# A mixture-of-experts kernel on one core: where the selection steps, the rounding of the expert weights and the gelus are placed

### Which function is being tuned?

```python
def attn(X):
    A1, A2 = Q1 @ K1.T * scaling, Q2 @ K2.T * scaling
    O = (softmax(A1) - lam * softmax(A2)) @ V
    O = O / sqrt(mean(O * O) + EPS) * rms_scale * (1.0 - LAMBDA_INIT)
    return O @ Wo.T                      # heads side by side

def ffn(x):
    probs = softmax(x @ gate_w)          # B x T x E
    top_p, top_idx = top_k(probs.T, 256) # for each batch and expert
    y = gelu(x[top_idx] @ w1) @ w2 * top_p
    return zeros.at[top_idx].add(y)

x = layernorm(X + attn(X))
out = layernorm(x + ffn(x))
```

### What was edited?

Within the attention slots, the normalisation of the gates, their repetition and the late selection steps of batch 0 move ahead of the second `at_low` and `row_max` on VectorE; the scan of the ties gets a slot of its own, and the indices are made one slot later in the order. The votes are bf16 matmuls. Four raw weight buffers replace two; ScalarE rounds the weights of experts 0 to 3 only, all of them earlier, and GpSimd those of experts 4 to 7. The gelu that `g_lo` is subtracted from is written back into its PSUM bank, so the bank is refilled only once `g_lo` is made. In the search of batch 1, eleven FFN halves are spread over the eight levels in place of eight, and two more (in place of one) over the ties. Two jobs in place of three are scattered ahead of the gathers of batch 1, and more gathers of batch 0 come ahead of the weights.

```diff
@@ -51,6 +51,8 @@
     HOTS = 4
+    RAWS = 4
+    LAST = [1, 2, 3, 5, 6, 8, 9, 11]
     assert LEVELS * LB == 32 and REP == 16 and E * TB == NC and CT == 2 and FT == 4 and NCH == 2
@@ -74,13 +76,14 @@
     G_GATE = 89
-    G_EXP, G_NORM, G_REP = 90, 91, 92
+    G_EXP = 90
     G_ROWS = (95, 99)
...
     G_VOTES = [102 + 2 * lv for lv in range(LEVELS)]
-    G_TIES, G_LIM, G_OFF, G_BD, G_TOK = 117, 119, 121, 122, 123
+    G_TIES, G_LIM, G_OFF, G_TOK = 117, 119, 121, 123
     G_CUM = (123, 124)
     G_GATHER = 126
+    M_NORM, M_REP, M_SCAN, M_CHOOSE, M_PICK, M_SPREAD, M_IDX = 91, 92, 118, 120, 122, 123, (125, 126)
     WINDOW = [G_GATE, *G_VOTES, G_LIM, G_OFF, G_TOK]
@@ -187,10 +190,9 @@
         w_lo = [w_part(q_lo, at_lo, e) for e in range(E)]
-        raws = [a.rearrange("p (w f c) -> p w f c", w=2, f=FT) for a in (raw_a[:, :], attn[:, 0, :])]
+        raws = [a.rearrange("p (w f c) -> p w f c", w=2, f=FT) for a in (raw_a[:, :], *(attn[:, n, :] for n in (0, 2, 3)))]
         g_hi, g_lo = ([t[:, 1].rearrange("p k n -> p (k n)")[:, n * FT * CAP:(n + 1) * FT * CAP].rearrange(
             "p (f c) -> p f c", c=CAP) for n in range(2)] for t in (at_hi, at_lo))
-        gelu = [attn[:, 2 + n, :].rearrange("p (f c) -> p f c", c=CAP) for n in range(2)]
         xs_hi, xs_lo = ([xk_part(t, 0)[:, n * CAP:(n + 1) * CAP] for n in range(2)] for t in (xk_hi, xk_lo))
@@ -231,6 +233,7 @@
         tri = sb("tri", [P, P])
+        grp_b = sb("grp_b", [P, P], BF16)
         part = sb("part", [P, 1], I32)
@@ -427,19 +430,18 @@
             w2_v = w2.rearrange("e (f p) c -> e p f c", p=P)
-            sp.wait_ge(scores_ready, 2 * TILES)
             for e in range(E):
-                if e == 1:
-                    sp.wait_ge(t_ready, 250)
-                if e > 1:
-                    sp.wait_ge(w_split, 2 * (e - 1))
-                if e == E // 2:
+                if 0 < e < RAWS:
+                    sp.wait_ge(t_ready, (250, 254, 256)[e - 1])
+                if e >= RAWS:
+                    sp.wait_ge(w_split, 2 * (e - RAWS + 1))
+                if e == E - 2:
                     store_x1(1)
...
                     load_vals(1)
-                sp.dma_start(raws[e % 2][:, 0], w1_v[e]).then_inc(w_in[e % 2], 16)
-                sp.dma_start(raws[e % 2][:, 1], w2_v[e]).then_inc(w_in[e % 2], 16)
+                sp.dma_start(raws[e % RAWS][:, 0], w1_v[e]).then_inc(w_in[e % RAWS], 16)
+                sp.dma_start(raws[e % RAWS][:, 1], w2_v[e]).then_inc(w_in[e % RAWS], 16)
             for n in range(2):
@@ -614,12 +616,21 @@
+            def w_round(e):
+
+                pool.wait_ge(w_in[e % RAWS], 32 * (e // RAWS + 1))
+                pool.wait_ge(w_hi_done, 2 * e)
+                if e == E // 2:
+                    pool.wait_ge(u_ready, 31)
+                for w in range(2):
+                    pool.tensor_copy(w_hi[e][:, w], raws[e % RAWS][:, w]).then_inc(w_hi_done, 1)
+
             def w_lower(e):
...
                     pool.wait_ge(w_hi_done, 2 * e + w + 1)
-                    pool.tensor_tensor(w_lo[e][:, w], raws[e % 2][:, w], w_hi[e][:, w].bitcast(F32),
+                    pool.tensor_tensor(w_lo[e][:, w], raws[e % RAWS][:, w], w_hi[e][:, w].bitcast(F32),
                                        ALU.subtract).then_inc(w_split, 1)
@@ -647,26 +658,33 @@
             wl_part(STEPS - 1)
-            for n in range(2, 6):
+            for n in range(2, 7):
                 gather_rows(n // CT, n % CT)
-            for t in range(END, TILES, GT):
-                norm_end(t)
+            norm_end(END)
+            for n in range(7, 9):
+                gather_rows(n // CT, n % CT)
+            norm_end(END + GT)
+            norm_end(END + 2 * GT)
             ln_pows(1, 0)
             ln_pows(1, 1)
+            gather_rows(4, 1)
             pool.wait_ge(gate_step, 11)
             for e in range(2, E):
+                if e >= RAWS:
+                    w_round(e)
                 w_lower(e)
-                for n in range(6 + 2 * (e - 2), min(6 + 2 * (e - 1), 2 * E)):
-                    gather_rows(n // CT, n % CT)
+                if e % 2 == 1:
+                    for k in range(CT):
+                        gather_rows(5 + (e - 3) // 2, k)
             pool.wait_ge(w_split, 2 * E)
             pool.iota(tok_row, pattern=[[1, N]], base=0, channel_multiplier=0).then_inc(row_ready, 1)
-            for q in range(3):
+            for q in range(2):
                 scatter(q)
...
                     gather_rows(q, k)
-            for q in range(3, E):
+            for q in range(2, E):
                 scatter(q)
@@ -764,10 +782,8 @@
                     if w == 0:
-                        act.wait_ge(w_in[e % 2], 32 * (e // 2 + 1))
-                        if e == E // 2:
-                            act.wait_ge(u_ready, 31)
-                    act.activation(w_hi[e][:, w], raws[e % 2][:, w], ACT.Copy).then_inc(w_hi_done, 1)
+                        act.wait_ge(w_in[e], 32)
+                    act.activation(w_hi[e][:, w], raws[e][:, w], ACT.Copy).then_inc(w_hi_done, 1)
@@ -779,9 +795,9 @@
                 if y == 2:
-                    act.wait_ge(w_split, 2 * (E - 1))
+                    act.wait_ge(w_split, 2 * (RAWS + 1))
                 if y == 6:
-                    act.wait_ge(idx_ready, CT * B)
+                    act.wait_ge(hit_ready, LEVELS * B)
                 for k in range(CT):
@@ -801,12 +817,11 @@
                     f = slice(2 * half, 2 * half + 2)
-                    src = up_ps[half].rearrange("p (f c) -> p f c", c=CAP)
                     act.wait_ge(up_ready, n + 1)
-                    need(act, g_split, n - 3)
-                    act.activation(gelu[q % 2][:, f, :], src, ACT.Gelu).then_inc(gelu_ready, 1)
                     need(act, down_ready, q - 1)
-                    act.activation(g_hi[q % 2][:, f, :], src, ACT.Gelu).then_inc(g_hi_done, 1)
+                    act.activation(g_hi[q % 2][:, f, :], up_ps[half].rearrange("p (f c) -> p f c", c=CAP),
+                                   ACT.Gelu).then_inc(g_hi_done, 1)
+                    act.activation(up_ps[half], up_ps[half], ACT.Gelu).then_inc(gelu_ready, 1)
@@ -869,26 +884,23 @@
             w_round(1)
+            w_round(2)
             u_high(31)
...
             xs_round(0)
+            w_round(3)
             gate_exps(1)
...
             rows_copy(1, 1)
-            ffn(0)
-            w_round(2)
-            for n in range(1, 9):
+            for n in range(LAST[LEVELS - 1] + 2):
                 ffn(n)
-                if n % 2 == 1:
-                    w_round(3 + n // 2)
-            w_round(7)
             signs(1, 0)
             signs(1, 1)
-            for n in range(9, 2 * JOBS + 3):
+            for n in range(LAST[LEVELS - 1] + 2, 2 * JOBS + 3):
                 ffn(n)
@@ -1174,6 +1187,9 @@
                                   accum_out=n_eq[:, :]).then_inc(tie_step, 1)
+
+            def ties_scan(b):
+
                 dve.wait_ge(tie_step, 11 * b + 2)
@@ -1260,8 +1276,8 @@
                     dve.wait_ge(g_hi_done, n + 1)
-                    dve.tensor_tensor(g_lo[q % 2][:, f, :], gelu[q % 2][:, f, :], g_hi[q % 2][:, f, :].bitcast(F32),
-                                      ALU.subtract).then_inc(g_split, 1)
+                    dve.tensor_tensor(g_lo[q % 2][:, f, :], up_ps[half].rearrange("p (f c) -> p f c", c=CAP),
+                                      g_hi[q % 2][:, f, :].bitcast(F32), ALU.subtract).then_inc(g_split, 1)
@@ -1300,6 +1316,20 @@
                     u_low(r // GT)
+                if G == M_NORM:
+                    gate_norm(0)
+                if G == M_REP:
+                    gate_rep(0)
+                if G == M_SCAN:
+                    ties_scan(0)
+                if G == M_CHOOSE:
+                    ties_choose(0)
+                if G == M_PICK:
+                    ties_pick(0)
+                if G == M_SPREAD:
+                    ties_spread(0)
+                if G in M_IDX:
+                    indices(0, M_IDX.index(G))
                 if exists(G - LAG_T2):
@@ -1322,10 +1352,6 @@
                     ln_sums()
-                if G == G_NORM:
-                    gate_norm(0)
-                if G == G_REP:
-                    gate_rep(0)
                 if G in [G_COUNT, *G_VOTES[:-1]]:
@@ -1333,14 +1359,6 @@
                     ties_count(0)
-                if G == G_LIM:
-                    ties_choose(0)
-                if G == G_OFF:
-                    ties_pick(0)
-                if G == G_BD:
-                    ties_spread(0)
-                if G - 1 in G_CUM:
-                    indices(0, G_CUM.index(G - 1))
@@ -1378,20 +1396,24 @@
                 level_base(1, lv)
-                ffn(lv)
+                for n in range(LAST[lv - 1] if lv else 0, LAST[lv]):
+                    ffn(n)
                 level_step(1, lv)
+            last = LAST[LEVELS - 1]
             ties_count(1)
-            ffn(8)
+            ties_scan(1)
```

(25 more changed lines are left out.)

### What does the profiler show before the change?

The page is one execution under the profiler, slowest core; times in us unless marked ns, Lnnn a source line. Parts: engine busy times, 40 slices in busy tenths (PEclk is TensorE's granted clock), DMA queues, the critical chain, the costliest instruction groups (busy, mean ns, idle before and its releaser), DMA issues.

```text
span 951.7 us, 15079 instructions
## 1 busy us (share of the span) xinstructions
PE 883.0 (93%) x4670; PEld 745.3 (78%) x4672; DVE 722.7 (76%) x1208; ACT 751.7 (79%) x1462; POOL 640.2 (67%) x1023
## 2 busy tenths in 40 slices
PE   6899999999999999999999999999999999756595
PEld 4578888888888888888888878888887777656584
DVE  6777777777777777777777787799998884794386
ACT  4888888888888888888888888888888786655353
POOL 3766767676777777767678666767676666488821
PEclk9999999999999999999999999999999999777798
DMA  5000100000100000100001000101000002142221
GB/s 161 2 28 1 29 1 28 1 29 1 29 1 28 1 29 1 29 1 28 1 29 45 23 7 2 31 1 29 1 18 1 18 4 82 51 116 38 44 56 45
DMA packets 42271, 25.44 MB, mean 27 GB/s; under 512 B 5408, under 2 KB 40256, under 8 KB 42192
## 3 DMA queue, kind: packets, MB, share of 16 engines
q1 hardware_dynamic: 38864, 21.20, 7.7%
q0 software_dynamic: 3328, 3.28, 2.2%
HBM read 20.14 MB, written 4.33 MB: 26 GB/s over the span
## 4 chain that ended last, share of the span: by engine, by line
PE 78%; DVE 7%; issue 4%; ACT 4%; POOL 3%; another core or an unknown queue 1%; DMA 1%; SPq 0%; POOLq 0%; DVEq 0%; ACTq 0%
PE t_ps L1461 11%; PE ring_b L1426 6%; PE ring_b L1424 6%; PE ring_a L1424 6%; PE ring_a L1426 6%; PE ring_b L1425 6%; PE ring_a L1425 6%; PE u_ps L1424 6%; PE u_ps L1426 5%; PE u_ps L1425 5%; PE o_ps L1424 2%; PE o_ps L1425 2%; PE o_ps L1426 2%; DVE negmax L962 2%
## 5 line engine op out<-in xcount | busy, mean ns | idle before, releaser
L585 POOL TENSOR_TENSOR attn<-prob 128x1024 f32<-128x1024 f32 x128 | 308.1, 2407 | 187.5 <-ACT prob L723 179.0
L969 DVE TENSOR_TENSOR at_lo<-t_ps,at_hi 128x512 fp32r<-128x512 f32 x253 | 173.7, 687 | 91.7 <-ACT at_hi L706 91.7
L962 DVE TENSOR_REDUCE negmax<-ring_a 128x1 f32<-128x1024 f32 x128 | 156.6, 1223 | 61.5 <-PE ring_a L1426 59.7
L706 ACT ACTIVATE at_hi<-t_ps 128x512 fp32r<-128x512 f32 x253 | 151.3, 598 | 49.2 <-PE t_ps L1461 48.3
L1461 PE MATMUL t_ps<-ident,attn 128*128 128x128 f32 x1012 | 152.7, 273 | 10.1 <-DVE at_lo L969 9.9
L962 DVE TENSOR_REDUCE negmax<-ring_b 128x1 f32<-128x1024 f32 x128 | 156.0, 1218 | 1.9 <-PE ring_b L1426 0.9
L1461 PEld LDWEIGHTS t_ps<-ident,attn 128*128 128x128 f32 x1012 | 124.7, 140 | 37.0 <-DVE at_lo L969 16.3
L723 ACT ACTIVATE prob<-prob,coef 128x1024 f32<-128x1024 f32 x128 | 147.5, 1152 | 2.6 <-POOL coef L547 2.6
L717 ACT ACTIVATE prob<-ring_a,negmax 128x1024 f32<-128x1024 f32 x128 | 142.7, 1115 | 5.8 <-DVE negmax L962 5.2
L717 ACT ACTIVATE prob<-ring_b,negmax 128x1024 f32<-128x1024 f32 x128 | 142.5, 1113 | 1.2 <-DVE negmax L962 1.2
L1424 PE MATMUL ring_b<-xt_hi,q_hi 128*128 128x512 f32 x256 | 111.5, 435 | 2.2 <-ACT prob L717 2.2
(11 more groups left out here) (440 smaller groups left out, 1870.3 us busy)
## 6 DMA issues: line engine op xcount, KB each, us to landing
wq_s<-in_L_attn_Wq SPq DMA_DIRECT2D x16, 128.0 KB, 2.5
wk_s<-in_L_attn_Wk SPq DMA_DIRECT2D x16, 128.0 KB, 2.7
wv_s<-in_L_attn_Wv SPq DMA_DIRECT2D x16, 128.0 KB, 2.1
wvt_s<-in_L_attn_Wv_T SPq DMA_DIRECT2D x16, 128.0 KB, 2.5
wot_s<-in_L_attn_Wo_T SPq DMA_DIRECT2D x16, 128.0 KB, 2.7
raw_a<-in_L_ffn_w SPq DMA_DIRECT2D x8, 256.0 KB
attn<-in_L_ffn_w SPq DMA_DIRECT2D x8, 256.0 KB
xres<-in_L_attn_X SPq DMA_DIRECT2D x2, 512.0 KB, 7.8
```

The costliest lines, as they stand in the source:

```text
L585: pool.tensor_tensor(attn[:, t % AB, :], prob[:, t % 2, 1, :], prob[:, t % 2, 0, :], ALU.add).then_inc(attn_ready, 1)
L706: act.activation(at_hi[:, g % 2, half * GT:(half + 1) * GT, c], t_bank(t, half)[:, :].rearrange("p (k q) -> p k q", q=P), ACT.Copy).then_i ...
L962: dve.tensor_reduce(negmax[:, par, m:m + 1], ring[m][:, :], axis=AX.X, op=ALU.max, negate=True).then_inc(negmax_ready, 1)
L969: dve.tensor_tensor(at_lo[:, g % 2, k, c], t_bank(t, half)[:, :].rearrange("p (k q) -> p k q", q=P), at_hi[:, g % 2, k, c].bitcast(F32), A ...
```

### How long did it take before?

| | before |
|---|---|
| median of 3 runs (lowest, highest) | 944.48 us (943.84, 946.27) |
| the profiled execution, its span | 953.46 us, 951.7 us |
| busy: PE, DVE, ACT, POOL | 883.0, 722.7, 751.7, 640.2 us |
| PE busy, granted clock, 650 to 700 us | 50.00 of 50 us, 1.00 |
| PE busy, granted clock, 700 to 750 us | 47.35 of 50 us, 1.00 |
| PE busy, granted clock, 850 to 860 us | 2.17 of 10 us, 0.67 |
| PE busy, granted clock, 880 to 890 us | 5.70 of 10 us, 0.80 |
| PE busy, granted clock, 890 to 900 us | 4.07 of 10 us, 0.54 |
| PE busy, granted clock, 910 to 920 us | 10.00 of 10 us, 1.00 |

### What happened to the run time?

Run time went down by 1.7%.

| | before | after |
|---|---|---|
| median (lowest, highest) | 945.04 us (943.84, 946.27), 4 runs | 928.33 us (928.05, 930.3), 4 runs |
| ratio, 95% interval | | 0.9828 (0.9808 to 0.9847) |
| span of the profiled execution | 951.7 us | 928.6 us |
| last combination of the two softmaxes starts | 793.89 us | 784.29 us |
| indices of batch 1 complete | 863.47 us | 852.18 us |

The account below looks back on a forecast made before the run. TensorE fills attention almost without gaps, so only its waits cost there; at the end, batch 1's experts wait for their gathers. 944.5 - 2.5 (attention) - 7 (gathers) + 1 (PSUM bank) = 936 us, range 929 to 943 us.

Parts of the forecast that it names:

- The attention term: Attention, 640 to 790 us: moving batch 0's steps into VectorE's waiting time returns about 2.5 of TensorE's 5.4 us wait for `at_lo`.
- The gather term: Middle of the end: indices of batch 1 near 862 us, gathers near 862.5 us, 7 us earlier, and the rest follows.
- The way to the other side: End: search stretched by 5 us, GpSimd at scatters at 867 us, gathers after 873 us, kernel 948 us; slower had 0.07.
- The gelu in PSUM: Search of batch 1: `g_lo` with one operand in PSUM regains most of about 5 us lost beside GpSimd subtracts.
- Two jobs scattered ahead: Ahead of batch 1's gathers: four scatters left, of 1.86 us each, GpSimd at the gathers by about 861 us.
- The 1 us given back: Late stage: holding the PSUM bank longer, through gelu then `g_lo`, costs 1 us, with about 4 us between uses.

### Why was the prediction right in direction and too small?

The forecast was 936 us (929 to 943): 2.5 us less for attention, 7 us less for earlier gathers of batch 1, 1 us more for a PSUM bank held longer. Measured: 928.33 us, 16 to 17 us less than before. A good third to nearly half of that, 6.0 to 7.5 us, comes from moving a few small VectorE instructions of attention out of the time in which GpSimd reads SBUF; the forecast had 2.5 us for it.

**The attention term failed, and it is the main reason.** The prediction took the 5.4 us for which TensorE waited for `at_lo` as the whole loss, put it down to slots in which VectorE also carries the selection, and expected half of it back by using VectorE's idle time. Measured: with only the moved steps put back into their old slots the changed kernel took 937.15 us instead of 928.33, 7.5 us by the ratios; with only those moves the kernel before gained 6.0 us. The cause is not the amount of work but its company: behind the addition of the output these steps stood beside GpSimd's combination of the two softmaxes and were held until it ended. Instructions over 64 and 256 columns took 2.50 us there and take 0.27 and 0.35 us at the new place; two of 8 columns took 1.87 and 1.72 and take 0.17. The prediction knew this hold from the end of the kernel, where it read a subtraction of 3.13 us in place of 0.68 beside GpSimd, and did not look for it in attention. Three extra instructions in each of eight slots showed it by itself: with two inputs in SBUF, 8.9 us more for the eight slots behind the addition, nothing ahead of the second `at_low`; with a reduction of one input, nothing at the late place either. That the inputs decide is shown on a subtraction of 512 columns at the end: with one of its two inputs in PSUM all 32 took 0.67 to 0.69 us, with both in SBUF up to 3.13 us in the kernel before, and up to 7.05 us in the changed kernel once its gelus were put back into SBUF. The rows for this were in the profile of before: a 64-column instruction of 2.50 us.

This is what the Trainium skill states in "SBUF — State Buffer", section "Who interferes with whom": VectorE's second SBUF port is shared with GpSimd, a VectorE instruction with two SBUF inputs contends with a GpSimd instruction that reads SBUF, and so does one in a 2-port mode, which a `tensor_scalar` that writes no accumulator can enter, while `tensor_reduce` does not on trn2. This case's traces agree in each point: 2.50 us with two inputs, 2.50 us for the `tensor_scalar` of 256 columns, 0.72 us for three reductions beside the combination, and 1.28 us for every accumulating `tensor_scalar` of the search beside GpSimd's subtractions.

**The second error is that the wait was read from a window (640 to 790 us) and taken as the ceiling.** The 5.4 us left out the normalisation of the gates, which was held too (2.07 us for 64 columns in slot 91, 0.23 us after); over the whole run TensorE's wait for `at_lo` fell from 9.9 to 3.5 us, 6.4 us, and the moves shortened the way from the eighth to the last combination by 7.7 us. The forecast of "half of it back" had no row behind it.

**The gather term was right in kind and about right in size.** Predicted: gathers 7 us earlier, started by the indices and no longer by GpSimd. Counted from the last combination of attention, the first gather came after 75.8 us before (869.70 - 793.89) and after 66.8 us (857.72 - 790.93) with the changed kernel's slots put back, 9.0 us earlier; that kernel was 8.8 us faster than before, some 0.8 us of it from the bf16 votes. The forecast for all of this was 6 us (7 less 1), so the end was 2.8 us short, attention 3.5 to 5 us. In the changed kernel itself it came after 67.9 us (852.21 - 784.29), 7.9 us earlier. GpSimd indeed waits for the indices (4.6 us), but far more clearly than predicted: its scatters were done at 847.6 us, not 861, since its lowerings start at 812.03 instead of 825.85 us (9.6 of these 13.8 us come from the earlier end of attention, the rest from the change at the end) and a rounding costs it 0.59 us and not 1.25. The way to the other side that the prediction feared, a search stretched by 5 us with matmuls at half clock and GpSimd late at 867 us, did not come: the search with its indices took 33.6 us in place of 39.5, and the granted clock from 830 to 850 us was 1.00 (0.67 and 0.85 before), after 0.72 from 820 to 830 us.

**The gelu in PSUM was predicted as a saving of most of 5 us in the search; in the changed kernel it carries more.** With the gelus of batch 0 written to SBUF again, that kernel took 942.28 us, ratio 0.9959 in place of 0.9828. GpSimd's added roundings close the gaps between its instructions, and a `g_lo` that reads two SBUF tensors then waits 7.05 and 5.36 us. The loss of 12.4 us is more than the 8.8 us that all of the end gained. It was measured with TensorE still waiting for `g_lo` before it refills the bank, so whether the rest of the end without this part would be slower than before is not shown. By itself, in the kernel before, the same edit brought only 2.6 us (943.06 us), because there GpSimd started the gathers at 867.57 us, 6.2 us after the indices. The parts of the end belong together; their gains do not add.

**Two jobs scattered ahead in place of three did not bring the gathers forward.** By the prediction's figures (GpSimd at 861 us, indices at 862) two more scatters of 1.86 us would have made the gathers late. With three jobs scattered ahead again the first gather came at 851.49 us (852.21 with two) and the kernel took 927.67 us, within the interval. The indices decide, and the scatters fit into the wait for them.

**The 1 us given back** for the PSUM bank agrees with the trace: TensorE waited 1.9 us in all for `g_lo` before refilling the bank. No run isolates it.

Open: the scatters that are left run until 896.9 us and TensorE then idles 9.0 us for their sums; with the last scatter 5.1 us earlier that wait fell by 2.9 us and the median hardly moved; longer DMAs behind it took 1.5 us and a later stretch 0.9 us, in one execution each. The 8.8 us of the end are not divided among the four raw buffers, the roundings moved to GpSimd and the FFN halves in the search, of which none was taken back alone. The higher granted clock from 830 to 860 us (0.99 to 1.00 in place of 0.67 to 0.85) came with them; what it is worth is not separated either.

### What carries over to other kernels?

Look in the profile for VectorE instructions whose time does not fit their shape (64 columns in 2.50 us) and read what GpSimd does beside them; if they end together, move the instruction to where GpSimd is idle or on tiny operands, or give it one operand in PSUM, and only then ask how much work VectorE has. When more work is given to GpSimd, the gaps that VectorE slipped through close, so check every VectorE instruction with two SBUF inputs in that stretch. The hold counts as busy time of VectorE, so the idle times do not show it.

### What was not expected of the hardware?

- A held VectorE instruction was not let in between GpSimd's instructions when these followed each other without a gap: 7.05 us for a subtraction of 0.68 us, across a row of roundings and subtractions from 818.68 to 825.84 us. The Trainium skill ("SBUF — State Buffer", "Who interferes with whom") says that the pair is held for the whole instruction and the other blocks; here the block outlasted several instructions.
- It is not always so. Eight normalisations of VectorE (`tensor_scalar`, 128 columns each) beside four subtractions of GpSimd took 6.11 us together in place of 2.13 us before, the longest single one 1.42 us. In the changed kernel that goes with the earlier start of GpSimd's lowerings: the search begins 34.3 us after the last combination in place of 30.1 (33.2 us in the changed kernel with the moved steps put back, 30.4 and 30.3 us in the kernel before with the moves alone and with the gelus in PSUM alone). No run undoes it alone.
- GpSimd rounds 128x512 from f32 in 0.59 us, where its subtraction of the same size takes 1.25 us.
